# A sandwich layer on 8 cores: variance of a tanh taken without its mean, and four reorderings of engine queues

### Which function is being tuned?

```
x = x + layernorm(attn(layernorm(x)))       # linear attention, 16 heads of 64
x = x + layernorm(ffn(layernorm(x)))

attn: q, k, v = per-head 64x64 projections of x;  phi = elu + 1
      kv = phi(k)^T v;  z = sum of phi(k);  den = phi(q) z + 1e-6
      out = concat(phi(q) kv / den) @ Wo
ffn:  tanh(((x @ weight) @ aux_weight1) @ aux_weight2 + bias)   # all 1024x1024
layernorm: (x - m) / sqrt(var + 1e-5), no gain and no bias
```

### What does the change do?

The variance of the tanh: before, GpSimd computed minus the mean (mean4), and ScalarE squared tanh minus its mean. After, ScalarE squares (sum - 1024 * tanh) straight from tanh's own row sum, and the factor 1024 squared goes into the scale of the reciprocal standard deviation; mean4 and its semaphore are gone, and the shift is computed from the sum. In slots with no k tile square4 comes before square2, in the others behind it. VectorE does the second half of the q scaling ahead of x1 in its slot. The attention of tile 31 is done in slot 30 together with tile 30. On the sync queue the small store of the reciprocals comes first in its slot, ahead of the transposition, and the broadcast stays behind the loads; the spread comes ahead of the load of x. The denominators' product comes earlier in its slot on TensorE, and its copy earlier on ScalarE. The v pieces of the second sequence move by one place in slots 12 to 15.

```diff
-    return 1, {12: [None, None, 0], 13: [1, None, 2], 14: [3, None, 4], 15: [5, 6, 7]
+    return 1, {12: [None, 0, 1], 13: [2, None, 3], 14: [4, None, 5], 15: [6, 7, None]
                }.get(s, [None] * 3)
...
+def b_tiles(T):
+
+    s = T - B0
+    if s == NG - 2:
+        return [NG - 2, NG - 1]
+    return [s] if 0 <= s < NG - 2 else []
...
             for T in range(-1, SLOTS):
                 s = T - B0
-                if b_tile(T - 1) is not None:
-                    turn2(s - 1)
+                b = den_at(T - 1)
+                if b is not None:
+                    keep(b)
+                for g in b_tiles(T - 1):
+                    turn2(g)
...
-                b = den_at(T - 1)
                 if b is not None:
                     broadcast(b)
-                if s >= 0 and s + 3 < NG:
-                    load_b(s + 3)
                 b = den_at(T)
                 if b is not None:
                     spread(b)
+                if s >= 0 and s + 3 < NG:
+                    load_b(s + 3)
...
-            def mean4(g):
-                j = g % 2
-                e.wait_ge(a_t, g + 1)
-                if g >= 2:
-                    e.wait_ge(a_s4, g - 1)
-                e.tensor_scalar(nm4_s[j][:], ss_s[j][:, 2:3], -1.0 / D, 0.0,
-                                ALU.mult, ALU.add).then_inc(g_m4, 1)
...
-                rstd(3, r4_s[j][:], ss_s[j][:, 3:4], 1.0 / D).then_inc(g_r4, 1)
+                rstd(3, r4_s[j][:], ss_s[j][:, 3:4], 1.0 / D ** 3).then_inc(g_r4, 1)
...
-                e.wait_ge(g_m4, g + 1)
-                small(e.tensor_scalar(mb4_s[j][:], nm4_s[j][:], r4_s[j][:], 0.0,
-                                      ALU.mult, ALU.add))
+                small(e.tensor_scalar(mb4_s[j][:], ss_s[j][:, 2:3], r4_s[j][:], -1.0 / D,
+                                      ALU.mult, ALU.mult))
...
-                if b_tile(T) is not None:
-                    attend(s)
+                for g in b_tiles(T):
+                    attend(g)
+                if b is not None and T >= B0:
+                    den(b, s)
...
-                if b is not None and T >= B0:
-                    den(b, s)
...
-                if b_tile(T) is not None:
-                    resid(s)
+                if scale_at(T) is not None and scale_at(T)[1]:
+                    scale_q(*scale_at(T))
+                for g in b_tiles(T):
+                    resid(g)
...
-                if scale_at(T) is not None:
-                    scale_q(*scale_at(T))
                 if kvs[1] is not None:
                     kv_out(seq, kvs[1])
+                if scale_at(T) is not None and not scale_at(T)[1]:
+                    scale_q(*scale_at(T))
...
             def square4(g):
-                j = g % 2
-                e.wait_ge(g_m4, g + 1)
+
+                j = g % 2
                 e.wait_ge(a_t, g + 1)
                 if g >= 2:
                     e.wait_ge(g_r4, g - 1)
-                e.activation(junk(), t_b[j], AF.Square, bias=nm4_s[j][:],
+                e.activation(junk(), t_b[j], AF.Square, bias=ss_s[j][:, 2:3], scale=-float(D),
                              accum_out=ss_s[j][:, 3:4]).then_inc(a_s4, 1)
...
-                if b_tile(T - 3) is not None:
+                if b_tile(T - 3) is not None and k_tile(T - 1) is None:
                     square4(s - 3)
-                if b_tile(T) is not None:
-                    square2(s)
+                for g in b_tiles(T):
+                    square2(g)
+                if b_tile(T - 3) is not None and k_tile(T - 1) is not None:
+                    square4(s - 3)
+                if den_at(T) is not None and T >= B0:
+                    den_out(den_at(T))
...
-                if den_at(T) is not None and T >= B0:
-                    den_out(den_at(T))
```

More of the change, by code:

```diff
@@ L146, in build_nc @@
     mb3_s = [A(f"mb3_s{i}", [128, 1], F32) for i in range(2)]
-    nm4_s = [A(f"nm4_s{i}", [128, 1], F32) for i in range(2)]
     r4_s = [A(f"r4_s{i}", [128, 1], F32) for i in range(2)]
@@ L197, in build_nc @@
         g_xn2 = sem("pool_xn2")
-        g_m4 = sem("pool_m4")
         g_r4 = sem("pool_r4")
@@ L307, in spread, with keep @@
                             ).then_inc(s_den, 16)
-            def broadcast(b):
+            def keep(b):
                 e.wait_ge(v_rd, b + 1)
@@ L312, in broadcast @@
                             ).then_inc(s_rden, 16)
+            def broadcast(b):
                 e.wait_ge(s_rden, 16 * (b + 1))
@@ L441, in rstd2, with norm3 @@
                 rstd(1, r2_s[j][:], ss_s[j][:, 0:1], 1.0 / D).then_inc(g_r2, 1)
-            def norm3(g, before):
+            def norm3(g):
                 j = g % 2
@@ L449, in norm3 @@
                                       ALU.mult, ALU.add))
-                before()
                 settle()
@@ L466, in _ @@
                 s = T - B0
-                if NG + 1 <= s < NG + 3:
-                    mean4(s - 3)
                 if T < B0 and k_tile(T + 1) is not None:
@@ L474, in _ @@
                     rstd4(s - 3)
-                if b_tile(T) is not None:
-                    rstd2(s)
+                for g in b_tiles(T):
+                    rstd2(g)
                 if b_tile(T - 3) is not None:
@@ L480, in _ @@
                     norm1(k_tile(T + 1))
-                if b_tile(T) is not None:
-                    norm3(s, lambda: mean4(s - 2) if s >= 2 else None)
+                for g in b_tiles(T):
+                    norm3(g)
         @block.tensor
@@ L822, in _ @@
                     qf(q_at(T)[0])
-                if scale_at(T) is not None:
-                    scale_q(*scale_at(T))
                 if kvs[1] is not None:
                     kv_out(seq, kvs[1])
+                if scale_at(T) is not None and not scale_at(T)[1]:
+                    scale_q(*scale_at(T))
+                if kvs[2] is not None:
+                    kv_out(seq, kvs[2])
                 if b_tile(T - 3) is not None:
                     finish(s - 3)
-                if kvs[2] is not None:
-                    kv_out(seq, kvs[2])
                 if len(q_at(T)) > 1:
@@ L911, in tanh @@
                     e.wait_ge(v_y, g - 1)
-                    e.wait_ge(g_m4, g - 1)
                 e.activation(t_b[j], ps_ffn(g)[:], AF.Tanh, accum_out=ss_s[j][:, 2:3]).then_inc(a_t, 1)
@@ L970, in _ @@
                     weight_sums(T)
-                if den_at(T) is not None and T >= B0:
-                    den_out(den_at(T))
                 if kvs[1] is not None:
                     kv_out(seq, kvs[1])
-                if b_tile(T) is not None:
-                    square3(s)
+                for g in b_tiles(T):
+                    square3(g)
                 if kvs[2] is not None:
```

### What did one profiled run look like?

How to read it: one execution, slowest core, us unless ns; L and a number is a source line. 1 busy time by engine, 2 the same in 40 slices (tenths; PEclk the granted TensorE clock), 3 DMA queues, 4 the chain that set the end, 5 groups by cost and what they waited for, 6 DMA issues and landing times.

```text
span 527.0 us, 9484 instructions; the slowest of 8 cores (516.9 to 527.0 us)
## 1 busy us (share of the span) xinstructions
PE 404.3 (77%) x2624; PEld 191.4 (36%) x2624; DVE 273.4 (52%) x325; ACT 319.7 (61%) x462; POOL 306.6 (58%) x522
## 2 busy tenths in 40 slices
PE   0535689988887776986597979969959959969861
PEld 0334355543443432432243434424424414424320
DVE  2344378895999544361753646643543551343221
ACT  1758468975765435775276667757756764444651
POOL 4577756863244446467775555654664674576653
PEclk9999999998999978997797989979979988989977
DMA  7999994457753769415946933843853852774332
GB/s 182 259 262 256 244 272 170 162 112 198 179 98 98 198 143 243 128 38 134 236 118 157 231 112 111 245 128 95 195 175 103 196 167 64 209 229 121 101 80 120
DMA packets 80420, 86.54 MB, mean 164 GB/s; under 512 B 55152, under 2 KB 63472, under 8 KB 80368
## 3 DMA queue, kind: packets, MB, share of 16 engines
q1 hardware_dynamic: 73392, 64.44, 46.5%
q10 hardware_dynamic: 4608, 16.78, 10.0%
q0 software_dynamic: 2368, 4.72, 6.3%
HBM read 60.88 MB, written 16.91 MB: 148 GB/s over the span
## 4 chain that ended last, share of the span: by engine, by line
PE 26%; issue 20%; DMA 17%; POOL 12%; DVE 12%; ACT 8%; SPq 2%; POOLq 1%; ACTq 1%; DVEq 0%
PE PS_H L487 10%; PE PS_A L487 9%; POOL r_s L380 5%; DMA first<-x 5%; DMA xn2t_b<-big_aq 4%; DVE big_aq L776 4%; PE PS_G L487 4%; POOL ve_s L378 3%; DMA xb_b<-wt 3%; ACT junk_b L930 3%; PE PS_K L487 2%; DVE kf_b L715 2%; DMA rden_scratch<-rden_r 2%; DVE qf_b L767 1%; ACT exq_b L880 1%
## 5 line engine op out<-in xcount | busy, mean ns | idle before, releaser
L487 PE MATMUL PS_H<-big_wt,xn2t_b 128*128 128x512 bf16 x432 | 104.2, 396 | 17.6 <-DMA xn2t_b<-big_aq 16.1
L380 POOL TENSOR_TENSOR r_s<-ve_s,pw_s 128x1 f32<-128x1 f32 x128 | 81.2, 634 | 19.0
L378 POOL TENSOR_SCALAR ve_s<-ss_s 128x1 f32<-128x1 f32 x96 | 29.2, 305 | 98.1 <-ACT junk_b L939 41.3
L776 DVE SCALAR_TENSOR_TENSOR big_aq<-PS_A,r_s,xb_b 128x1024 f32<-128x1024 f32 x24 | 30.6, 1275 | 87.1 <-POOL r_s L380 87.0
L487 PE MATMUL PS_A<-big_a,qf_b 128*128 128x512 bf16 x256 | 66.6, 420 | 11.1 <-DVE big_aq L776 7.3
L939 ACT ACTIVATE junk_b<-big_aq,nm_s 128x1024 bf16<-128x1024 f32 x32 | 36.8, 1151 | 60.5 <-DVE big_aq L776 60.4
L487 PEld LDWEIGHTS PS_H<-big_wt,xn2t_b 128*128 128x128 bf16 x432 | 42.8, 101 | 75.9 <-issue 32.5
L921 ACT ACTIVATE junk_b<-big_aq,nm_s 128x1024 bf16<-128x1024 f32 x32 | 36.9, 1152 | 37.2 <-POOL nm_s L411 37.2
L715 DVE SCALAR_TENSOR_TENSOR kf_b<-ex_b,kf_b 128x1024 bf16<-128x1024 bf16 x32 | 43.8, 1370 | 21.6 <-ACT ex_b L870 21.3
L783 DVE SCALAR_TENSOR_TENSOR big_aq<-big_aq,r_s 128x1024 f32<-128x1024 f32 x32 | 41.7, 1304 | 16.9 <-POOL big_aq L431 16.9
L723 DVE SCALAR_TENSOR_TENSOR qf_b<-exq_b,qf_b 128x1024 bf16<-128x1024 bf16 x32 | 47.6, 1488 | 4.0 <-ACT exq_b L880 4.0
(11 more groups left out here) (96 smaller groups left out, 691.0 us busy)
## 6 DMA issues: line engine op xcount, KB each, us to landing
first<-x ACTq DMA_DIRECT2D x32, 512.0 KB, 5.7
xb_b<-x SPq DMA_DIRECT2D x32, 512.0 KB, 5.3
y<-big_aq SPq DMA_DIRECT2D x32, 512.0 KB, 3.4
rdbc_b<-rden_scratch SPq DMA_DIRECT2D x16, 512.0 KB, 6.9
xb_b<-wt SPq DMA_DIRECT2D x8, 512.0 KB, 12.7
xb_b<-wo SPq DMA_DIRECT2D x8, 512.0 KB, 8.1
big_a<-a POOLq DMA_DIRECT2D x1, 2048.0 KB, 41.6
big_aq<-a POOLq DMA_DIRECT2D x1, 2048.0 KB, 74.5
```

The lines of the kernel that those rows point to most:

```text
L378: small(e.tensor_scalar(ve, var, scale, float(EPS_LN), ALU.mult, ALU.add))
L380: return e.tensor_tensor(dst, ve, pw_s[:], ALU.pow)
L487: return e.matmul(out, lhsT, rhs, start=start, stop=stop, skip_group_check=True)
L776: e.scalar_tensor_tensor(x1_b[g % 5], ps_att(g)[:], r2_s[g % 2][:], xb_b[xb_index(g) % 3][:], ALU.mult, ALU.add).then_inc(v_x1, 1)
```

### How long did it take before?

| what | value |
|---|---|
| median of 3 runs | 533.72 us (526.57 to 534.27) |
| profiled execution, its own time | 528.6 us |
| its span on the slowest core | 527.0 us (other cores 516.9 to 527.0) |
| granted TensorE clock, mean by core | 0.924 to 0.938 |
| TensorE matmul busy | 404.3 us, 77% |
| ScalarE busy | 319.7 us, 61% |
| GpSimd busy | 306.6 us, 58% |
| VectorE busy | 273.4 us, 52% |
| HBM traffic over the span | 148 GB/s |

### What happened to the run time?

New time over old: 0.936, so faster.

| | before | after |
|---|---|---|
| median | 534.0 us (526.57 to 536.82, 4 runs) | 497.66 us (494.97 to 500.39, 4 runs) |
| ratio | | 0.936, 95% interval 0.9308 to 0.9413 |
| profiled execution, its own time | 528.6 us | 500.39 us |
| span, slowest core / median of the cores | 527.0 / 524.5 us | 498.7 / 489.8 us |
| granted TensorE clock, mean by core | 0.924 to 0.938 | 0.957 to 0.973 |

The change shortened the kernel's time by 6.4%. The ratio is taken from fast runs alone, since some executions fall in a slower state of the chip; so it is not the quotient of the two medians (0.932), and further down a run of 514.32 us with the old order of the sync queue is not counted. Parts of the page of the changed kernel: busy time by engine, and the chain that ended last by engine.

A forecast was written before the change was run, and what follows sets the result against it. No engine is full in the attention slots; a loop of small steps through GpSimd, ScalarE and x1 sets them. Gains of 16 + 8 + 5 - 5 = 24 us give 510 us, between 498 and 525.

The forecast's parts named there:

- Scaling: Block starts: second half of q scaled ahead of x1 lets the first attention product start sooner; half of 15.7 us, 8 us.
- The mean out of the loop of small steps: Attention slots without k features: removing ScalarE's wait for GpSimd's mean of tanh saves 0.9 us in about 18 slots, 16 us.
- The last attention one slot sooner: Kernel end: the last x1 ran 8.7 us behind the one before; tile 31 right behind tile 30 saves about 5 us.
- The store and the spread: Sync queue: an earlier spread and store take little more off the time; no separate size given.
- the strongest risk: Small store ahead of the transposition: a late reciprocal delays every block's FFN input some 3 us, giving about 529 us.
- Contention between VectorE and GpSimd: After the change, this contention, with TensorE as the next limit, should give back about 5 us.

### Why was the prediction right, and which terms were mis-sized?

The prediction was 510 us, between 498 and 525, faster. The measured ratio is 0.936, 534.0 to 497.66 us: the direction was right, and the gain of 34 to 36 us was larger than the 24 forecast. It sits at the edge of the range: the median of 497.66 us is just under it, 0.936 of 534.0 us (499.8) just inside.

The main cause, the largest single part, is the second half of the q scaling moved in front of x1. With it put back alone, the changed kernel took 514.99 us, 0.969 of the kernel before where the whole change has 0.936; done alone in the old kernel, it gave 2.0%. The steps into a new block of four tiles, 13.00 and 13.04 us before, are 8.34 and 8.49 us now.

The forecast had the order of its terms the other way round: 16 us for the mean of tanh taken out of the loop, 8 us for the scaling. That the sum still came to the edge of the range is partly luck, since what was counted too high for the mean and the last tile stood in for what was counted too low for the scaling and the sync queue.

- Scaling, forecast 8 us: mis-sized. The prediction took half of the 15.7 us that TensorE waited for the scaled q. Between tiles 8 and 30 the move is worth 12.8 us alone and 14.7 us when it is undone. What was left out is that the wait can also lower the clock: behind a wait of 5.86 us the first attention product of tile 20 took 6.20 us at a granted clock of 0.57, and 3.62 us without the wait, at 1.00. The slow product adds 2.6 us to such a wait, and the price had only the wait in it. No run keeps these waits and takes the slow clock away, so how much of the miss is the clock, and how much the choice of a half, is not shown.
- The mean out of the loop of small steps, forecast 16 us as 0.9 us in 18 slots: the mechanism was right, the size too large. A late slot that neither a block start nor the scaling lengthens fell from 8.43 to 7.76 us, by 0.67: the idle 0.89 us of ScalarE became 0.20, because the squaring must still wait for tanh's own row sum. And the slots right behind a block start did not move (9.27 us with and without the mean): TensorE sets them, busy for all of the 9.27 us in the one of tile 20 to 21 before. Between tiles 8 and 30 the mean is worth 8.9 us alone and 7.4 us undone, and 2.7 us behind tile 30 either way; in time, 1.3% alone and 2.4% undone.
- The last attention one slot sooner, forecast 5 us: 2.0 us by the traces (31.7 us from the x1 of tile 30 to the end with it undone, 29.7 with it), too little to show in the time. The x1 of tile 31 came 7.5 us sooner against that of tile 30, but the two transpositions and the two last FFN products then follow each other, and the first of these products, behind a wait of 4.88 us, takes 5.30 us instead of 3.62.
- The store and the spread, forecast as "little more": 5.3 us over the first eight tiles (90.5 us in the old order, 85.2 in the new), 504.87 us in all with the old order put back. The prediction named the store ahead of the transposition as the strongest risk; the old order, with its two stops of 2.9 us until the store had landed, was the worse one. The chain of waits of before did show a transposition behind this store (5.19 us for the store, from 238.79 us on, the transposition at 246.69), and the prediction had not used it.
- Contention between VectorE and GpSimd, forecast to give back 5 us with TensorE as next limit: it is there, 3.1 us over the four slots that hold the second half of the scaling when that is moved alone. The limit of a late slot is now GpSimd and not TensorE: it starts the statistics for x1 0.09 us after the end of its step before. This is read from the trace, and no run tested it.

Between tiles 8 and 30, where 23.5 us went, the parts add up: scaling, mean and sync order give 14.7, 7.4 and 1.0 us when each is undone, 23.1 in all. So little is left there for the changes that had no run of their own: the denominators' product and copy earlier in the slot, the order of the two squarings beside k tiles, the moved v pieces, and a copy of kv that VectorE now makes ahead of its last sum.

In front of tile 8 the parts are not independent. The first eight tiles take 90.7 us before, 91.3 with the scaling alone, 90.0 with the new sync order but the scaling put back, and 85.2 with both: neither pays there without the other. In the whole time, scaling and mean give 2.0% and 1.3% alone and take back 3.3% and 2.4% undone. How the rest of this difference divides was not settled; the slowest of eight cores, which sets the time, differs from the median core by up to 11 us in these profiles (526.6 against 515.6 us with the mean out alone). By the median core of the profiled executions the two single edits are equal (516.0 us with the scaling alone, 515.6 with the mean out alone), so that the scaling is the larger part rests on the two undone runs and on the stretch from tile 8 to 30.

### What carries over to other kernels?

Where an instruction gates the first product of a block, put it in the engine's order by who waits for it and not by the stage it belongs to; VectorE was idle for 5.5 us ahead of x1 in a late slot, waiting on another engine anyway. Price a stall of TensorE with the slow clock that the products behind it may get. A link taken out of a loop between engines saves its idle time less the next wait in the same place, and only in the slots which that loop sets.

### What did the runs show of the hardware?

Behind a wait of TensorE of 5.86 us, and behind one of 3.35 us that had another of 1.75 us shortly ahead of it, 16 matmuls took 6.20 and 6.39 us, at granted clocks of 0.57 and 0.55; at full clock they take 3.62. Behind a wait of 3.44 us in another run they took 3.61: the length of the wait alone does not tell. A 128x1 instruction on GpSimd, 0.26 us by itself, took 1.27 us beside VectorE's scaling and sums of 128x1024. The read of a row sum on ScalarE took 0.19 us, and the activation that takes this sum as its bias started 0.20 us after the read had ended.
